# Sixteen of 39 expert tiles run beside the last batch's routing

## The edit

After six of eight batches the counts of the experts say which tiles are already full. A first table takes 16 such full tiles (two passes of eight). It is computed by VectorE during the last batch's attention, and the rows of the first eight are loaded then too. After the attention the engines run these 16 tiles, and at fixed tiles (`beside(i)`) each engine does its piece of the last batch's way: outputs to channels, projection, mean and variance, layer norm, logits, gate, ranks, counts, second table. A second table gives the other 23 tiles; their rows are loaded once the last scatters and the paddings have landed. To make this possible the expert stage's buffers move to places that are free by then (the first batches' `x_sb` and `v_all`, instead of `probs` and `oT`), the banks of PSUM are split between the two, all eight paddings are issued by SyncE, and the two passes are unrolled. At the end, seven tiles instead of three take the way with single variances and stores, GpSimd computes only the power of each group's scale (three small operations move to VectorE or fall away), and the last stores are ordered otherwise.

The three lists of `if i == ...` stand in this order: VectorE's, ScalarE's, TensorE's.

```diff
-GROUPS = NT // GROUP
+GROUPS = (PASSES - 1) * STEP // GROUP
 
 FINISH_AT = {2: (-4, -3), 3: (-2, -1), 6: (0, 1), 7: (2, 3)}
+FINAL_AT = {5: (0, 1)}
+
+
+EARLY = 2 * STEP
+assert EARLY <= (B - 2) * QB - (E - 1)
...
+        old_v = v_all[:, :, :].rearrange("p t d -> p (t d)")
+        old_x = x_sb[:, :, :].rearrange("p t d -> p (t d)")
+        chosen = old_v[:, 0:GROUP * WCOLS].rearrange("p (k c) -> p k c", c=WCOLS)
+        x_at = (0, STEP * ROW, STEP * ROW + 2 * S, STEP * ROW + 2 * S + 2 * P, STEP * ROW + 2 * S + 2 * P + 2 * D)
+        rows, hidT, xT, yb = (old_x[:, a:z_].rearrange("p (k r) -> p k r", k=k)
+                              for a, z_, k in zip(x_at, x_at[1:], (STEP, 2, 2, 2)))
+        assert GROUP * WCOLS <= (B - 1) * QB * D and x_at[-1] <= (B - 2) * QB * D
+        res = rest[:, 0].rearrange("p h (k d) -> p h k d", d=D)
+        final = rest[:, 1].rearrange("p h (k d) -> p h k d", d=D)
...
+        final_last = znT[:, :, :].rearrange("p k (t d) -> p (k t) d", d=D)
...
+        LAST_TOKENS, LAST_PROJECT, LAST_RANKS, LAST_X1, LAST_CHANNELS, LAST_LOGITS = 5, 5, 5, 6, 7, 7
+        UP, DOWN = 1, 3
...
-            store_pads(sp, mybir.EngineType.SP, range(E // 2))
+            sp.wait_ge(sm["y_ok"], B - 2)
             sp.wait_ge(sm["table_ok"], 1)
-            ready = [first_row(k) for k in range(2)]
-            sp.wait_ge(sm["routed_out"], 16 * TILES)
-            sp.wait_ge(sm["pads_out"], 16 * E)
+            sp.wait_ge(sm["routed_out"], 16 * QB * (B - 2))
             for k in range(STEP):
-                load_rows(k, ready[k] if k < len(ready) else first_row(k))
+                load_rows(k, first_row(k))
 
             def reload(r, tiles):
                 for k in range(tiles):
@@ -518,7 +526,12 @@
                     sp.wait_ge(sm["fstat_ok"], STEP * r + k + 1)
                     load_rows(k, at)
 
-            with sp.Fori(0, PASSES - 2) as r:
+            reload(0, STEP)
+            store_pads(sp, mybir.EngineType.SP, range(E))
+            sp.wait_ge(sm["table_ok"], 2)
+            sp.wait_ge(sm["routed_out"], 16 * TILES)
+            sp.wait_ge(sm["pads_out"], 16 * E)
+            with sp.Fori(1, PASSES - 2) as r:
                 reload(r, STEP)
             reload(PASSES - 2, NT - STEP * (PASSES - 1))
...
+            pool.wait_ge(sm["route_link"], 1)
             slots_of(B - 2)
+            scatter(B - 2)
             last_rstd()
-            scatter(B - 2)
-            slots_of(B - 1)
-            scatter(B - 1)
-
-
-            def scale_of(n):
+
+
+            def pow_of(n):
                 h = n % 2
-                pool.wait_ge(sm["faggr_ok"], GROUP * (n + 1))
-                pool.tensor_scalar(fvar[:, h], f_mv[:, h, :, 1], EPS, None, ALU.add).then_inc(sm["fmom_link"], 1)
-                pool.wait_ge(sm["fmom_link"], 3 * n + 1)
-                pool.tensor_tensor(frstd[:, h], fvar[:, h], half[:, :], ALU.pow).then_inc(sm["fmom_link"], 1)
-                pool.wait_ge(sm["fmom_link"], 3 * n + 2)
-                pool.tensor_tensor(fshift[:, h], f_mv[:, h, :, 0], frstd[:, h], ALU.mult)\
-                    .then_inc(sm["fmom_link"], 1)
-                pool.wait_ge(sm["fmom_link"], 3 * (n + 1))
-                pool.tensor_scalar(fshift[:, h], fshift[:, h], -1.0, None, ALU.mult).then_inc(sm["frstd_ok"], 1)
...
+                pool.wait_ge(sm["fvar_ok"], n + 1)
+                if n > 1:
+                    pool.wait_ge(sm["final_ok"], GROUP * (n - 1))
+                pool.tensor_tensor(frstd[:, h], fvar[:, h], half[:, :], ALU.pow).then_inc(sm["fpow_ok"], 1)
...
+            pow_of(0)
+            store(0, (0, 1))
+            store(0, (2, 3))
+            slots_of(B - 1)
+            pow_of(1)
+            scatter(B - 1)
+            store(1, (0, 1))
+            for n in range(2, GROUPS):
+                pow_of(n)
+                store(n - 1, (2, 3))
+                store(n, (0, 1))
+            last_rstds(0, 2)
+            store(GROUPS - 1, (2, 3))
+            last_store(0)
+            last_rstds(2, 4)
+            last_store(1)
+            last_store(2)
+            last_rstds(4, 6)
+            last_store(3)
+            last_rstds(6, LAST)
+            for c in range(4, LAST):
+                last_store(c)
...
+            def first_table():
+
+                to = slice(0, EARLY)
+                counts(B - 3)
+                link(V.tensor_scalar(ends0[:, :], count[:, :], 1.0 / P, -(P - 1) / (2.0 * P), ALU.mult, ALU.add))
+                link(V.tensor_scalar(ends1[:, :], ends0[:, :], ROUND, None, ALU.add))
+                link(V.tensor_scalar(tiles_of[:, :], ends1[:, :], -ROUND, None, ALU.add))
+                ends = sums()
+                link(V.tensor_scalar(capped[:, :], ends[:, :], float(EARLY), None, ALU.min))
+                V.tensor_copy(done[:, 0:1], capped[:, 0:1])
+                link(V.tensor_tensor(done[:, 1:], capped[:, 1:], capped[:, 0:E - 1], ALU.subtract))
+                link(V.tensor_scalar(weight_of[:, :], done[:, :], -float(P), float(CAP), ALU.mult, ALU.add))
+                experts_of(EARLY, capped, weight_of, to)
+                link(V.tensor_tensor(table_f[:, 0, to], table_f[:, 0, to], rows_at[:, to], ALU.add))
+                V.tensor_copy(table[:, :, to], table_f[:, :, to]).then_inc(sm["table_ok"], 1)
...
+            def last_counts():
+                counts(B - 1)
+                V.tensor_copy(pad_at[:, :], base[0:1, :]).then_inc(sm["pads_ok"], 1)
...
+            def last_table():
+
+                n, to = NT - EARLY, slice(EARLY, NT)
+                experts_of(n, sums(), weight_of, to)
...
+                if (g, kc, i) == (2, 0, 0) and last:
+                    first_table()
...
+                if i == 2:
+                    last_mean()
+                if i == 3:
+                    last_x1()
+                if i == 6:
+                    for step in range(6):
+                        gate(ob, step)
+                if i == 8:
+                    gate(ob, 6)
+                    gate(ob, 7)
+                if i == 9:
+                    last_counts()
+                if i == 11:
+                    last_table()
...
+            dve.wait_ge(sm["vs_ok"], NG * (B - 1))
+            dve.wait_ge(sm["later_lo"], 2 * (B - 2))
+            dve.wait_ge(sm["table_ok"], 1)
+            dve.wait_ge(sm["moe_weights"], MOE_WEIGHTS)
             choose(0, 0)
             choose(1, 1)
+            for half in range(2):
+                row_sums(ob, half)
+            for half in range(2):
+                normalise(ob, half)
             steps(0, True, False)
-            with dve.Fori(1, PASSES - 1) as r:
+            steps(1, False, False)
+            with dve.Fori(2, PASSES - 1) as r:
                 steps(r, False, False)
             steps(PASSES - 1, False, True)
...
+                if i == 0:
+                    copy_oT(ob)
+                if i == 4:
+                    copy_x1T(ob)
+                if i == 7:
+                    gate_exp(ob)
...
-            for half in range(2):
-                to_tokens(ob, half)
-            for half in range(2):
-                last_to_channels(half)
-            for half in range(2):
-                last_project(half)
-            pe.wait_ge(sm["y_ok"], B + 1)
-            x1_transposes(ob)
-            gate_logits(ob)
-            expert_ranks(ob)
...
+                if i == 0:
+                    to_channels(ob)
+                if i == 1:
+                    project(ob)
+                if i == 4:
+                    x1_transposes(ob)
+                if i == 5:
+                    gate_logits(ob)
+                if i == 7:
+                    expert_ranks(ob)
...
+                    if isinstance(i, int) and i < EARLY:
+                        beside(i)
 
             transpose_rows(0, 0, 0)
             transpose_rows(1, 1, 0)
+            for half in range(2):
+                to_tokens(ob, half)
             up(0, 0)
             steps(0, False)
-            with pe.Fori(1, PASSES - 1) as r:
+            steps(1, False)
+            pe.wait_ge(sm["table_ok"], 2)
+            with pe.Fori(2, PASSES - 1) as r:
                 steps(r, False)
             steps(PASSES - 1, True)
```

More of the change, by code:

```diff
@@ L226, in build @@
         table_f, table = sb("table_f", [1, 2, NT]), sb("table", [1, 2, NT], I32)
+        capped, done, onward, start = (sb(n, [1, w]) for n, w in
+                                       (("capped", E), ("done", E), ("onward", E - 1), ("start", 1)))
         limit = sb("limit", [1, 1])
[L230 to L237, removed]
+        old_v = v_all[:, :, :].rearrange("p t d -> p (t d)")
[7 more added lines that the diff above has]
+        final = rest[:, 1].rearrange("p h (k d) -> p h k d", d=D)
         fstats = sb("fstats", [P, 2, GROUP, 6])
@@ L755, in last_rstds, with last_store @@
                 pool.wait_ge(sm["last_fvar_ok"], z_)
-                pool.tensor_tensor(frstd_last[:, a:z_], fvar_last[:, a:z_], half[:, a:z_], ALU.pow)\
```

(140 more changed lines are left out.)

90 lines of the change are left out of this document (38 added, 52 removed).

## The program it belongs to

```python
zn = layernorm(z) * ln_w + ln_b
q, k, v = split_heads(zn @ W_qkv + b_qkv)              # 16 heads, 8 channels each
msa = softmax(q @ k.T / sqrt(8)) @ v                     # within each batch of 512 tokens
x = layernorm(z + (z + msa @ W_proj + b_proj))           # token by token
pb = softmax(x @ gate_w + gate_b)                        # 8 experts
e = argmax(pb)                                           # the one expert of the token
y = gelu(x @ w1[e] + b1[e]) @ w2[e] + b2[e]              # 128 -> 512 -> 128
out = layernorm(x + (x + pb[e] * y))
```

## Baseline

| what | us |
|---|---|
| time, median of 3 executions (lowest to highest) | 564.45 (564.38 to 566.79) |
| the profiled execution's own time, and its span | 565.14, 563.3 |
| TensorE busy in the span | 493.2 (88%) |
| VectorE, ScalarE, GpSimd busy | 432.1, 394.0, 264.0 |
| chain that ended last: TensorE, VectorE, GpSimd | 74%, 11%, 4% |

### One profiled run, no edit

How to read it: one execution, slowest core, us unless ns; L and a number is a source line. 1 busy time by engine, 2 the same in 40 slices (tenths; PEclk the granted TensorE clock), 3 DMA queues, 4 the chain that set the end, 5 groups by cost and what they waited for, 6 DMA issues and landing times.

```text
span 563.3 us, 11759 instructions
## 1 busy us (share of the span) xinstructions
PE 493.2 (88%) x3737; PEld 219.1 (39%) x3738; DVE 432.1 (77%) x1013; ACT 394.0 (70%) x879; POOL 264.0 (47%) x537
## 2 busy tenths in 40 slices
PE   6448999999999999999999999999999419999940
PEld 5202222333333333323333333323322319999940
DVE  5399999978988898899789888998951445677640
ACT  3306798788779778877887797787787107888750
POOL 2543325238426562853665272350431441577774
PEclk9858999999999999999999999999999759999985
DMA  5744215613623542264253215211000021221200
GB/s 152 213 148 137 73 53 170 160 38 115 207 59 93 184 129 48 78 199 105 65 174 110 68 41 188 77 48 63 26 2 3 19 76 44 59 61 52 61 31 14
DMA packets 51954, 51.36 MB, mean 91 GB/s; under 512 B 8398, under 2 KB 40625, under 8 KB 51900
## 3 DMA queue, kind: packets, MB, share of 16 engines
q1 hardware_dynamic: 48908, 45.93, 28.3%
q0 software_dynamic: 2272, 4.24, 2.1%
q10 hardware_dynamic: 720, 0.53, 0.3%
HBM read 28.64 MB, written 22.00 MB: 90 GB/s over the span
## 4 chain that ended last, share of the span: by engine, by line
PE 74%; DVE 11%; POOL 4%; issue 4%; DMA 3%; ACT 2%; SPq 0%; ACTq 0%; POOLq 0%; DVEq 0%
PE ps L1402 21%; PE ps L1367 14%; PE ps L1382 9%; PE ps L1392 8%; DVE negm L850 6%; PE ps L1616 5%; PE ps L1625 4%; PE ps L1503 2%; DVE negm L856 2%; PE ps L1423 2%; PE ps L1472 2%; PE ps L1444 1%; POOL out L749 1%; PE ps L1509 1%; DMA out<-oT,out_number 1%
## 5 line engine op out<-in xcount | busy, mean ns | idle before, releaser
L850 DVE TENSOR_REDUCE negm<-ps 128x1 f32<-128x512 f32 x480 | 305.4, 682 | 26.9 <-PE ps L1367 24.7
L1177 ACT ACTIVATE probs<-ps 128x512 f32<-128x512 f32 x512 | 271.9, 604 | 67.8 <-PE ps L1392 67.7
L1367 PE MATMUL ps<-ks,qs 64*128 64x512 bf16 x512 | 186.2, 398 | 20.3 <-DVE negm L856 7.4
L1382 PE MATMUL ps<-qs,ks 64*128 64x512 bf16 x512 | 153.2, 383 | 0.0
L1392 PE MATMUL ps<-q_low,k_low 64*128 64x512 bf16 x512 | 149.6, 379 | 0.0
L1402 PE MATMUL ps<-probs,vs 128*32 128x512 f32 x1024 | 136.4, 605 | 0.2 <-ACT probs L1177 0.2
L1367 PEld LDWEIGHTS ps<-ks,qs 64*128 64x128 bf16 x512 | 46.4, 94 | 145.3 <-DVE negm L850 81.8
L642 POOL CAST negm_p<-negm 128x16 bf16<-128x16 f32 x32 | 6.3, 196 | 118.2 <-DVE negm L850 108.8
L1392 PEld LDWEIGHTS ps<-q_low,k_low 64*128 64x128 bf16 x512 | 46.8, 95 | 27.9 <-issue 0.8
L1297 ACT ACTIVATE rest<-ps,probs 128x128 f32<-128x128 f32 x156 | 44.6, 376 | 13.6 <-PE ps L1616 13.4
L749 POOL DMA_INDIRECT out<-oT,out_number x36 | 37.1, 1032 | 15.3 <-issue 11.0
(11 more groups left out here) (180 smaller groups left out, 562.0 us busy)
## 6 DMA issues: line engine op xcount, KB each, us to landing
qs<-q_rows SPq DMA_DIRECT2D x63, 128.0 KB
ks<-k_rows SPq DMA_DIRECT2D x63, 128.0 KB
q_rows<-parts SPq DMA_DIRECT2D x14, 384.0 KB, 3.0
k_rows<-parts SPq DMA_DIRECT2D x14, 384.0 KB, 4.0
w_sb<-w SPq DMA_DIRECT2D x16, 256.0 KB, 3.3
probs<-routed SPq DMA_DIRECT2D x39, 65.0 KB, 1.8
x_sb<-z SPq DMA_DIRECT2D x8, 256.0 KB, 5.4
q_rows<-parts SPq DMA_DIRECT2D x7, 256.0 KB, 3.6
```

The source lines that it names most:

```text
L850: V.tensor_reduce(negm[:, v % 2, i % 2, i // (2 * QB), i // 2 % QB:i // 2 % QB + 1], ps[:, dve_bank("max", v, i), :], AX.X, ALU.max, negat ...
L1177: A.activation(probs[:, GRP * (kc % 2) + head, :], ps[:, act_bank("exp", s, i), :], ACT.Exp, scale=SCALE)\
L1367: T.matmul(ps[:, bank, :], qs[r, g, j, P * qb:P * (qb + 1)], ks[r, g, j, :], start=True, stop=True).then_inc(sm["max_ok"], 1)
L1382: T.matmul(ps[:, act_bank("exp", s, i), :], ks[r, g, j, keys], qs[r, g, j, :], start=True, stop=False)
```

## Measured

The edit saved 3.3% of the run time.

The changed kernel takes 547.0 us (median of 4 executions, 546.12 to 548.03) where the kernel before took 565.14 us (4 executions, the three of the page before and one more, 564.38 to 566.79). The ratio is 0.9672, with a 95% interval of 0.965 to 0.9695: 18 us faster. The profiled execution took 546.67 us; its span is 544.8 us.

A forecast was written before the change was run, and what follows sets the result against it. One long dependent chain between attention and the expert tiles was taken to bound the kernel, and TensorE after it. Sum: 564.45 - 14.5 (tile 16 earlier) - 3.5 (end) = 546 us, range 538 to 554.

The forecast's parts named there:

- Tile 16 some 14.5 us earlier: From attention's end to tile 16: VectorE limits the 16 early tiles; tile 16 begins at about 481 us instead of 495.55.
- Rows of tile 16 land near the time when TensorE needs them: Before tile 16: its rows land near its start at about 481 us, because scatters and paddings come late.
- The remaining 23 tiles keep their time: Expert stage from tile 16 to TensorE's end: the remaining 23 tiles keep their 46.7 us.
- 3.5 us gained at the end: TensorE's end to last store's issue: 11 us for 14, a gain of 3.5 us, GpSimd having less to do.
- Slower because the interleaved chain stalls all engines: In the early tiles: all engines stall in fixed order, 16 tiles take over 59 us, ending about 568 us; chance 0.03.

## Looking back

### Why the prediction was right, and what was wrong in it

**Main cause.** The kernel gains 18 us because 16 expert tiles fill the stretch in which, before, the last batch went to routing alone. The change's new end by itself gains nothing: put into the kernel before without early tiles, it gave a ratio of times of 0.9998 (0.9986 to 1.001). Against that kernel, which ends in the same way, the changed one begins tile 0 1.9 us after the attention's last copy instead of 27.4 and takes 40.4 us for 16 tiles instead of 33.5. So it reaches tile 16 18.6 us earlier, counted from that copy; the spans differ by 19.4 us (the last store comes 58.0 us after tile 16 instead of 59.5). Two parts can be told apart: with the last batch's way done ahead of the tiles, so that the tiles cover chiefly the last scatters, paddings and loads, the kernel was 1.8% faster than before (10.3 us); weaving the way between the tiles gave the other 8.2 us. The Trainium skill says in "Perfetto Trace Analysis" (Optimization Strategy) that interleaving regimes with different most-contended engines may improve performance. The trace agrees: TensorE is busy 19.57 us from 440 to 460 us where it was busy 4.47 before.

**Tile 16 some 14.5 us earlier: right in size (15.6 us), wrong in its limit.** The forecast made VectorE the limit of the 16 tiles, at 44 us from 437 on: 25 for the tiles, 5 for fetching the experts' numbers, 11 for the last batch's way, 3 for moved operations and waits for the power. Tile 16 came 42.3 us after the attention's last copy, 40.4 us after tile 0, but the step that failed is the limit. Over the first half it was TensorE: 9.68 and 9.89 us busy of 10, VectorE 7.00 and 8.16. From tile 0 to tile 16 TensorE was busy 35.5 us, near the 36.5 that the forecast gave to TensorE alone, and idle for 4.9. VectorE was busy 30.2 us from 440 to 480 us, where tiles and way had been put at 36. The fetches, an estimate with no row beside it, show as 4.2 us of VectorE's idle time ahead of the weight copies, the waits for the power as 2.1 us. The largest holes of TensorE were 1.20 us behind two table loads of ScalarE, and 2.36 us behind VectorE's second table. Behind the second hole its granted clock was 0.50, the 1.2 GHz level, from 476 to 478 us, and two tiles took 5.57 us where 3.8 is usual. That the lost time brought the stretch near the 44 us of a wrong limit is luck.

**Rows of tile 16 land near the time when TensorE needs them: right.** The second table is written at 473.25 us, and SyncE's wait for the scatters and paddings ends at 473.9. With the table taken off VectorE (the last 23 tiles repeating earlier ones), the hole only moved to a wait of 2.68 us for rows, and the time was the same (ratio 0.9693, the changed kernel 0.9672). Only with these rows loaded without waiting as well did tile 16 come 3.0 us earlier, counted from the attention's end, with a ratio of 0.9629. The clock is no part of the difference between these two: it stayed at 1.00 in both, also behind the hole of 2.68 us.

**The remaining 23 tiles keep their time: nearly right.** They took 47.6 us, before 47.0 (the forecast read 46.7 from the windows).

**3.5 us gained at the end: right as a number, wrong as a gain.** From TensorE's end to the last store's issue the forecast took 11 us for 14, which is 3 us, and put down 3.5. It is 10.2 us after 13.7, so the 3.5 came out by luck. The step that failed is to count the end from TensorE's last matmul. The last stores hang on GpSimd's queue from the power of the last full group on: 19.6 to 19.85 us in all five kernels that have the new end as it stands, each operation starting at most 0.31 us after the one before it. The new end did shorten GpSimd's part: from the power of tiles 28 to 31 to the last store it took 22.2 us in the kernel before, and 19.8 with the new end and no early tiles. But the lighter GpSimd was paid for elsewhere. VectorE now waits for the power in the middle of its tile work, so in that kernel TensorE stood still for 3.8 us at eight places, the 39 tiles took 82.7 us instead of 78.7, and the power came 3.2 us later. With the shift of the layer norm computed on GpSimd again, and still no early tiles, they took 79.3 us and TensorE ended 3.3 us sooner, but GpSimd's closing stretch was 20.7 us and the last store stood 12.0 us behind TensorE's end instead of 10.2. The ratio was 0.9989 (0.9974 to 1.0004), no clear gain. So the forecast's sum held by a balance: against the kernel with the new end alone the early tiles gained 18.6 us where 14.5 were given, and the end gained nothing where 3.5 were.

**Slower because the interleaved chain stalls all engines: did not come.** By the forecast the 16 tiles would have had to take over 59 us for that; they took 40.4.

### What to carry to other kernels

Work that is known early can fill a long dependent way between two stages, and more than half of its worth was in its start here: starting ahead of the scatters, paddings and loads gave 10 us, and weaving the way between the tiles another 8. When several things release the next stage at nearly the same time, taking one away moves the hole and not the end; look for the second before paying for the first. Count the closing stretch from the engine whose queue runs without a break to the end, and see whether an operation moved off that engine puts a wait into the one that received it.

### What the runs showed of the hardware

A change between GELU and exponential on ScalarE took a table load of 1.28 us, and the next function began 0.02 us after it. The Trainium skill gives about 1283 ns for it in "ScalarE: Activation LUTs" (What ACT_TABLE_LOAD costs), and the trace agrees; it adds a drain of about 1380 ns, which does not show here: the operation before the load ended at 459.90 us, the load began at 459.92.

Eight paddings issued by SyncE alone took 6.88 us to issue, 0.86 us each; in the kernel before SyncE issued four in 2.85 us while ScalarE issued the other four in 2.93. The Trainium skill says in "Trainium Kernel Development and Optimization" (Key Constraints) that issuing from several engines saves the sequencer's issue time only, and these numbers agree as to the time of issue.

TensorE's granted clock was 0.83 from 470 to 480 us, around the hole of 2.36 us, and 0.50, the 1.2 GHz level, from 476 to 478 us; the eight up matmuls of tile 14 took 1.13 us right behind the hole, those of tile 15 took 1.92 us, where 1.06 is usual. In the kernel whose second table was copied TensorE stood still for 2.68 us at nearly the same place, the clock stayed at 1.00, and the up matmuls behind that hole took 1.06 us. So the length of the hole alone does not say whether the clock falls; what does, no run here shows.
